# The experts' first layer: one native fp32 product replaced by three fp32r products on split operands

### What is the reference?

```python
gates = xf @ gate_w + gate_b                     # xf: 2048 x 128
scores, idx = jax.lax.top_k(gates, 2)
g = jax.nn.softmax(scores, axis=-1)
Wte = zeros((T, 8)).at[arange(T)[:, None], idx].add(g)
def body(acc, p):
    w1e, b1e, w2e, b2e, we = p                   # w1e: 128 x 512, w2e: 512 x 128
    h = jax.nn.gelu(xf @ w1e + b1e, approximate=False)
    y = h @ w2e + b2e
    return (acc + we[:, None] * y, None)
```

### What was edited?

Before, `hidden` made each of its four products once, with native fp32 operands: the weights in `wbuf`, the tokens in `xg_t`. After, each operand is split into a high part, which is the value written as fp32r, and a low part, which is the rest, also as fp32r. The product is the sum, in the same PSUM bank, of high x high, high weights x low tokens, and low weights x high tokens.

The splitting is new work. ACT writes the high weights, 128 x 512 (`w1_hi`), in `split_w1`, one tile ahead of its Gelu. DVE writes the high tokens (`xg_hi`, in the place of the copy to `xg_t`), the low weights, 128 x 512 (`w1_lo`), and the low tokens (`xg_lo`), all in `take_tokens`. `hidden` waits for `xg_lo` as it waited for `xg_t`. Each new buffer has two copies. `output` is as it was, and so is all DMA traffic.

```diff
+        def split_w1(n):
+            act.wait_ge(sem(f"w_landed{n % WB}"), 16 * (n // WB + 1))
+            if n >= 2:
+                act.wait_ge(sem("hid_done"), HC * (n - 1))
+            act.activation(w1_hi[n % 2][:, :], wbuf[n % WB][:, 0:HID], ACT.Copy).then_inc(sem("w1_high"), 1)
+
+        split_w1(0)
+        split_w1(1)
         for n in range(NT):
+            if 1 <= n < NT - 1:
+                split_w1(n + 1)
             act.wait_ge(sem(f"w_landed{n % WB}"), 16 * (n // WB + 1))
...
-            dve.tensor_copy(xg_t[n % 2][:, :], bank[6 + n % 2][:, 0:SLOT]).then_inc(sem("xg_t_ready"), 1)
+            dve.tensor_copy(xg_hi[n % 2][:, :], bank[6 + n % 2][:, 0:SLOT]).then_inc(sem("xg_split"), 1)
+            dve.wait_ge(sem("w1_high"), n + 1)
+            dve.tensor_tensor(w1_lo[n % 2][:, :], wbuf[n % WB][:, 0:HID], w1_hi[n % 2][:, :].bitcast(F32),
+                              ALU.subtract)
+            dve.wait_ge(sem("xg_split"), n + 1)
+            dve.tensor_tensor(xg_lo[n % 2][:, :], bank[6 + n % 2][:, 0:SLOT], xg_hi[n % 2][:, :].bitcast(F32),
+                              ALU.subtract).then_inc(sem("xg_t_ready"), 1)
...
-                mm(bank[ch][:, 0:SLOT],
-                   wbuf[n % WB][:, ch * P:(ch + 1) * P], xg_t[n % 2][:, :]).then_inc(sem("hid_done"), 1)
+                cs = slice(ch * P, (ch + 1) * P)
+                mm(bank[ch][:, 0:SLOT], w1_hi[n % 2][:, cs], xg_hi[n % 2][:, :], stop=False)
+                mm(bank[ch][:, 0:SLOT], w1_hi[n % 2][:, cs], xg_lo[n % 2][:, :], start=False, stop=False)
+                mm(bank[ch][:, 0:SLOT], w1_lo[n % 2][:, cs], xg_hi[n % 2][:, :], start=False)\
+                    .then_inc(sem("hid_done"), 1)
```

More of the change, by code:

```diff
@@ L290, in flamingo @@
         xg = [sb(f"xg{i}", [P, 2, ROW], scope=d) for i in range(4)]
-        xg_t = [sb(f"xg_t{i}", [P, SLOT], scope=d) for i in range(2)]
+        xg_hi = [sb(f"xg_hi{i}", [P, SLOT], F32R, d) for i in range(2)]
+        xg_lo = [sb(f"xg_lo{i}", [P, SLOT], F32R, d) for i in range(2)]
+        w1_hi = [sb(f"w1_hi{i}", [P, HID], F32R, d) for i in range(2)]
+        w1_lo = [sb(f"w1_lo{i}", [P, HID], F32R, d) for i in range(2)]
         hid = [sb(f"hid{i}", [P, HC, SLOT], scope=d) for i in range(2)]
@@ L498, in _ @@
                 rstd_of(LN1 + k + 1, mv1[:, BT * k:BT * k + BT, :], var_eps[k % 2], rstd1[:, BT * k:BT * k + BT], BT)
-            pool.memset(we_pad[:, :, :], 0.0).then_inc(sem("we_pad_set"), 1)
-            pool.wait_ge(sem("w_inv_set"), 1)
+            pool.memset(we_pad[:, :, :], 0.0).then_inc(sem("consts_set"), 1)
+            pool.wait_ge(sem("v_w"), 4)
             for k in range(2 * CH):
@@ L718, in _ @@
             skewed(act, step_a, BATCH, lag=2)
-            act.wait_ge(sem("consts_set"), 3)
+            act.wait_ge(sem("consts_set"), 4)
             act.activation(silu_first[:, :], magic[:, :], ACT.Silu)
@@ L725, in _ @@
             act.wait_ge(sem("xn2_t_ready"), BATCH)
-            act.wait_ge(sem("x_inv"), 1)
+            act.wait_ge(sem("v_sig"), 4)
             for k in range(NBLK):
@@ L745, in both_silu @@
                 silu_block(s1)
-            act.wait_ge(sem("gu_scaled"), 1)
+            act.wait_ge(sem("v_sig"), 5)
             paired(act, both_silu, NBLK)
-            act.wait_ge(sem("h_inv"), 1)
+            act.wait_ge(sem("v_sig"), 7)
             for k in range(NBLK):
@@ L889, in ffn_scales @@
                 dve.wait_ge(sem("v_w"), 3)
[L890 removed]
+                dve.reciprocal(w_inv[:, 0:7], w_scale[:, 0:7]).then_inc(sem("v_w"), 1)
                 dve.tensor_scalar(sd_row[:, :], ident[:, :], w_scale[:, 6:7], None, ALU.mult)\
[L892 removed]
+                   .then_inc(sem("v_w"), 1)
             def norm(out, src, par, i):
@@ L1005, in _ @@
             dve.wait_ge(sem("v_sig"), 3)
-            dve.reciprocal(smalls[:, 1:2], smalls[:, 0:1]).then_inc(sem("x_inv"), 1)
+            dve.reciprocal(smalls[:, 1:2], smalls[:, 0:1]).then_inc(sem("v_sig"), 1)
             dve.tensor_scalar(gu_scale[:, :], w_scale[:, 0:6], smalls[:, 0:1], None, ALU.mult)\
-               .then_inc(sem("gu_scaled"), 1)
+               .then_inc(sem("v_sig"), 1)
             for k in range(NBLK):
@@ L1042, in _ @@
             dve.wait_ge(sem("v_zeroed"), 3)
-            dve.wait_ge(sem("gu_scaled"), 1)
+            dve.wait_ge(sem("v_sig"), 5)
             paired(dve, products, NBLK)
@@ L1050, in _ @@
                .then_inc(sem("v_sig"), 1)
-            dve.wait_ge(sem("v_sig"), 4)
-            dve.reciprocal(smalls[:, 3:4], smalls[:, 2:3]).then_inc(sem("h_inv"), 1)
+            dve.wait_ge(sem("v_sig"), 6)
+            dve.reciprocal(smalls[:, 3:4], smalls[:, 2:3]).then_inc(sem("v_sig"), 1)
             dve.tensor_scalar(smalls[:, 4:5], smalls[:, 2:3], tg[:, 2:3], None, ALU.mult).then_inc(sem("v_sig"), 1)
-            dve.wait_ge(sem("v_sig"), 5)
+            dve.wait_ge(sem("v_sig"), 8)
             dve.wait_ge(sem("sd_spread"), 1)
-            dve.tensor_scalar(sd_all[:, :], bank[7][:, 0:DM], smalls[:, 4:5], None, ALU.mult).then_inc(sem("sd_set"), 1)
+            dve.tensor_scalar(sd_all[:, :], bank[7][:, 0:DM], smalls[:, 4:5], None, ALU.mult).then_inc(sem("v_sig"), 1)
             def round_h(k):
@@ L1082, in scale_down @@
                 if k == 0:
-                    dve.wait_ge(sem("sd_set"), 1)
+                    dve.wait_ge(sem("v_sig"), 9)
                 else:
@@ L1371, in mm @@
                 return pe.matmul(out, lhsT, rhs, start=start, stop=stop, **kw)
-            pe.wait_ge(sem("ident_set"), 1)
+            pe.wait_ge(sem("p_zero"), 5)
             def step_a(s):
@@ L1453, in _ @@
             ins.then_inc(sem("ffn_w_turned"), 1)
-            pe.wait_ge(sem("sd_diag"), 1)
-            pe.wait_ge(sem("consts_set"), 4)
+            pe.wait_ge(sem("v_w"), 5)
+            pe.wait_ge(sem("consts_set"), 5)
             pe.wait_ge(sem("xn2_t_ready"), BATCH)
```

12 lines of the change are left out of this document (6 added, 6 removed).

### What did one profiled run look like?

One profiled execution on the slowest core, in us unless ns is written; L12 is line 12 of the kernel. 1 busy time (PEld: TensorE's weight loads), 2 busy tenths in 40 slices (PEclk: granted clock), 3 DMA queues, 4 the chain that ended last, 5 costly groups with the idle time before them and its releaser, 6 DMA issues.

```text
span 431.4 us, 7415 instructions
## 1 busy us (share of the span) xinstructions
PE 314.6 (73%) x2347; PEld 255.4 (59%) x2347; DVE 259.7 (60%) x836; ACT 197.0 (46%) x394; POOL 162.0 (38%) x285
## 2 busy tenths in 40 slices
PE   2478885442577899999999998941079999999400
PEld 1367774112335678878887786631059999999400
DVE  5647886698865879798888987344022222222152
ACT  1136663557524666656666565611034444444100
POOL 4241111711726010331635436447304454455522
PEclk9969996575555999999999999975569999999955
DMA  7336644552100111011111110001725778875071
GB/s 195 135 122 243 271 148 67 67 103 59 27 9 2 36 34 25 20 25 24 43 29 46 28 37 20 8 25 51 246 63 178 227 235 239 236 236 169 37 237 55
DMA packets 30618, 43.76 MB, mean 101 GB/s; under 512 B 5075, under 2 KB 24086, under 8 KB 30198
## 3 DMA queue, kind: packets, MB, share of 16 engines
q1 hardware_dynamic: 25798, 35.71, 29.0%
q0 software_dynamic: 3008, 6.23, 4.5%
q10 hardware_dynamic: 1776, 1.38, 1.0%
HBM read 21.99 MB, written 15.01 MB: 86 GB/s over the span
## 4 chain that ended last, share of the span: by engine, by line
PE 39%; issue 18%; POOL 17%; DVE 14%; DMA 7%; ACT 2%; DVEq 1%; SPq 0%; POOLq 0%; ACTq 0%
PE bank L1371 35%; POOL y_rows L642 10%; DMA k_all<-k_hi 3%; DVE nmax L1149 2%; POOL sorted_rows L595 2%; POOL k_all L311 2%; DVE x L1342 2%; DMA sorted_rows<-token_row,place 1%; DMA y_in<-y_rows 1%; DVE xn L896 1%; POOL x L536 1%; PE bank L1609 1%; PE bank L1397 1%; DVE q_st L1169 1%; DMA x<-in_x 1%
## 5 line engine op out<-in xcount | busy, mean ns | idle before, releaser
L816 ACT ACTIVATE probs<-bank 128x512 f32<-128x512 f32 x128 | 71.0, 596 | 40.2 <-PE bank L1371 40.0
L1149 DVE TENSOR_REDUCE nmax<-bank 128x2 f32<-128x512 f32 x128 | 82.2, 682 | 7.9 <-PE bank L1371 7.1
L831 ACT ACTIVATE hid<-bank,wbuf 128x256 f32<-128x256 f32 x92 | 39.6, 474 | 60.2 <-PE bank L1371 60.2
L642 POOL DMA_INDIRECT y_rows<-yout,to_row x46 | 44.0, 957 | 57.0 <-DVE yout L1331 49.6
L1371 PE MATMUL bank<-q_st,k_quad 128*128 128x256 f32 x256 | 55.6, 306 | 0.7 <-ACT probs L816 0.7
L1371 PE MATMUL bank<-k_quad,q_st 128*128 128x256 f32 x256 | 53.7, 297 | 2.9 <-DVE nmax L1149 1.8
L1371 PEld LDWEIGHTS bank<-q_st,k_quad 128*128 128x128 f32 x256 | 38.2, 190 | 14.3 <-ACT probs L816 8.7
L1371 PE MATMUL bank<-xg_t,wbuf 128*128 128x256 f32 x184 | 45.5, 392 | 1.2 <-DVE xg_t L1315 0.6
L1371 PE MATMUL bank<-wbuf,hid 128*128 128x128 f32 x368 | 44.7, 275 | 0.0
L1371 PEld LDWEIGHTS bank<-k_quad,q_st 128*128 128x128 f32 x256 | 40.7, 198 | 5.2 <-DVE nmax L1149 2.7
L1371 PEld LDWEIGHTS bank<-wbuf,hid 128*128 128x128 f32 x368 | 42.9, 192 | 0.1
(11 more groups left out here) (226 smaller groups left out, 602.3 us busy)
## 6 DMA issues: line engine op xcount, KB each, us to landing
wbuf<-in_moe_pack SPq DMA_DIRECT2D x23, 578.0 KB, 4.1
sorted_rows<-zeros SPq DMA_DIRECT2D x15, 572.0 KB, 4.2
k_quad<-k_all SPq DMA_DIRECT2D x64, 48.0 KB
xg<-sorted_rows SPq DMA_DIRECT2D x23, 132.0 KB, 3.5
ctx_in<-in_ctx SPq DMA_DIRECT2D x8, 128.0 KB, 3.0
x<-in_x SPq DMA_DIRECT2D x4, 256.0 KB, 4.6
k_all<-k_hi SPq DMA_DIRECT2D x16, 64.0 KB
k_all<-k_lo SPq DMA_DIRECT2D x16, 64.0 KB
```

What stands on the lines that cost most here:

```text
L642: pool.indirect_dma_start(out=y_rows[:, :], out_offset=bass.IndirectOffsetOnAxis(ap=to_row[n % 4][:, i:i + 1], axis=0), in_=yout[n % 3][:, ...
L816: act.activation(probs[quad % 2][:, j, :, :], bank[2 + j % 2][:, :] .rearrange("p (r s) -> p r s", r=2), ACT.Exp, scale=SC1)\
L831: act.activation(hid[n % 2][:, ch, :], bank[ch][:, 0:SLOT], ACT.Gelu, bias=wbuf[n % WB][:, B1P + ch:B1P + ch + 1]).then_inc(sem("gelued"), 1)
L1149: dve.tensor_reduce(nmax[m.par][:, gp, qt, :, j], bank[QUERY_BANKS[u % 3]][:, :].rearrange("p (r s) -> p r s", r=2), AX.X, ALU.max, negate ...
```

### What were the times without the change?

| | us |
|---|---|
| median of three runs | 432.61 |
| the profiled execution | 433.37 |
| its span, from the first to the last instruction | 431.4 |
| PE busy | 314.6 |
| DVE busy | 259.7 |
| ACT busy | 197.0 |
| POOL busy | 162.0 |

### What did the forecast say?

PE was taken to set the pace of the experts' tiles. Steady gain -4.9, late loads +2.5, start +0.5 and end -0.3 summed to -2.2 us, taking the median from 432.61 to 430.4 us; range 427.0 to 436.0.

### Did it help?

The edit saved 1.0% of the run time.

The changed kernel takes **428.77 us** (median of 13 runs, 425.71 to 431.66) where the kernel before takes 432.85 (13 runs, 431.57 to 434.27). The ratio is 0.990, 95% interval 0.987 to 0.993: 4.1 us less, with an interval of 3.2 to 5.5. The forecast was 2.2 us less, 430.4, so it lies 1.6 above the result and the result lies within the range. In the rows buffer numbers are left out, so `w_hi` and `w_lo` are `w1_hi` and `w1_lo`.

The account below looks back on a forecast made before the run.

Parts of the forecast that it names:

- steady gain: Experts' tiles 4 to 22: 18 tiles at 3.46 us instead of 3.73, 4.9 us gained before late loads are counted.
- PE's tile: One expert tile on PE: products 1.45, transposes 0.21, second layer 1.79 us; 3.45 in all, 0.28 less than before.
- rival D: First-layer products: weights not loaded under them, costing 0.55 us a tile, 12 us in all, 444 us; chance 0.03.
- The loop: Waits from a freed weight buffer through load and splits to the next `weigh`: 2.82 + L (transfer time) over two tiles.
- PE without gaps: Sign in the experts' stage: no gaps at 3.45 us a tile would mean a longer loop than thought.
- Late loads: Four weight loads of 5.0 to 5.5 us, each late by 0.9 to 1.4; 2.5 us lost, between 0 and 4.7.
- Start: Experts' first tiles: low parts delay tiles 0 and 1, shorter products win some back; 0.5 us lost at tile 4.
- then -0.8: Experts' start: tiles 1 to 4 win 0.28 us each, 0.8 in all, after tile 1's products begin 1.3 later.
- End and semaphores: The last tile's products give 0.3 us back; the merged semaphore counters cost nothing.
- A: Weight transfers stay out of the way: no late loads, L 3.9, a product 0.108 us; 426.0 us, chance 0.12.
- B: Weight loads become the bound: L grows to 5.2, 4.01 us a tile, slower at 437.8 us; chance 0.17.
- C: DVE's low weights and POOL's scatter preparation block each other: 0.25 us more a tile, 434.9 us; chance 0.07.

Follow-up runs that it names:

- e12: Changed kernel with three weight buffers instead of four, tile 3's weights loaded behind its rows: 491.81 us in one run.
- e5: Changed kernel plus 56 unused products on PE ahead of the experts' first token transposes: 429.49 us, ratio 0.990 to the kernel before.
- e7: Changed kernel with the low weights of tiles 0 and 1 made ahead of their token copies on DVE: 429.11 us, ratio 0.988 to the kernel before.
- e9: Changed kernel plus 56 unused PE products and eight more that wait for the sorted rows: 428.89 us, ratio 0.988 to the kernel before.
- e4: Kernel before with only the change's merged semaphore counters, native products and no splits: 433.77 us, ratio 1.001 to the kernel before.
- e2: Changed kernel with all splits made, but PE doing the native product of unsplit weights: 434.86 us, ratio 1.003 to the kernel before.
- e3: Changed kernel with three products from stale high weights, only tiles 0 and 1 split, no low parts: 427.11 us, ratio 0.985 to the kernel before.
- e6: Kernel before plus 56 unused products on PE ahead of the experts' first token transposes: 433.01 us, ratio 0.997 to the kernel before.
- e1: Changed kernel with six weight buffers instead of four: 427.20 us, ratio 0.987 to the kernel before.
- e8: Changed kernel with six weight buffers, 56 unused PE products and early low weights of tiles 0 and 1: 428.55 us, ratio 0.988 to the kernel before.
- e10: Kernel before plus 56 unused PE products and eight more that wait for the sorted rows: 430.09 us, ratio 0.994 to the kernel before.
- e11: Changed kernel with six weight buffers, early low weights, 56 unused products and eight waiting for sorted rows: 424.98 us, ratio 0.984 to the kernel before.

### Why the prediction came near

The sign and the order of the size were right, and so was the mechanism: PE's shorter tile, limited by loads that close a loop. That the total came within 1.6 us is in part luck: the steady gain was put 0.4 too low and the late loads 1.1 too high, while the start, in the one trace, cost 1.2 more than forecast. Term by term:

- **PE's tile.** 3.45 forecast, 3.44 measured. Products 1.51 instead of 1.45, since the first takes 0.20 and only the others 0.12, and the second layer 1.71 instead of 1.79; the two errors cancel. A product behind products of its own kind costs 0.12, as the earlier trace rows had it, so rival D was wrong. (Its own price was low too: twelve loads of 0.197 are 2.36, so 0.63 a tile, not 0.55.) By the Trainium skill, FP8 and Floating Point Precision, section TensorE Precision Notes, a true FP32 product is four passes; the estimate of 1.30 that the prediction worked out from it does not agree with the trace, which has 1.51.
- **The loop.** Forecast 2.82 + L, measured 2.59 + L (e12). The two hand-offs between engines that I put at 0.10 each don't add up like that: from the load's landing to ACT there is none left over, and from `w_hi` to `w_lo` it is 0.66 for 0.72; the other 0.07 are overlaps of DVE's short operations. At L = 4.1 the loop is 3.35 us a tile, so PE sets the pace, not the loop; the loop decides from L = 2 x 3.44 - 2.59 = 4.29. So the steady gain without late loads is not 4.9 but 67.22 - 61.88 = 5.3. The sign that the prediction named for this, PE without gaps, came; its reading there, "the loop is longer than I think", should say shorter.
- **Late loads.** Forecast +2.5, between 0 and 4.7. Four traces with four buffers, three products and all splits (after, e5, e7, e9) stand 0.6, 1.2, 1.2 and 2.6 above the 61.88 of six buffers: 1.4 at the mean. The mechanism holds in single tiles: a load of 5.21 is 0.92 above 4.29 and cost 0.94; one of 4.55 is 0.26 above and cost 0.34. In the one pair of neighbours seen the second cost little, 0.16. Two things were too large: the lateness of each load, counted from 4.1 where 4.29 is the limit, and the number of late loads: of loads of 5 us or more two of these traces have none, one has one and one has three, where I counted four. (By the prediction's own terms the span for this is 427.9 to 432.6, not 428.0 to 432.8.)
- **Start.** Forecast +0.5, measured +1.7 in the profiled pair. The parts up to tile 1's products were right: tile 0's products 0.94 later (forecast 0.94), 2.69 long (2.9), tile 1's products 1.0 later than in the kernel before (1.3). The step that failed is the one behind: "then -0.8" was +0.7, since tile 1 ran at half clock (2.70 us from its products to the next transposes, in the kernel before 1.80). "The granted clock should stay 1.00 from tile 1 on" was wrong. Nor is it shown that the splits make the rise late: e4 has it as late without them. Between kernels with equal rise the start costs 1.9 for splits alone (e2 against before) and nothing for the whole change (after against e4).
- **End and semaphores.** Forecast -0.3 and 0, measured -0.2 (one pair of traces) and 0 within 0.3%.
- **Rivals.** A was right in that late loads cost less, wrong in a product of 0.108. B would need loads of 2 x 3.73 - 2.59 = 4.9 us throughout; the median was 4.2, though e3 shows that a row of nine loads can be longer than that. C: `w_lo` took 0.68 to 0.70 in all 23 tiles, also where POOL's indirect DMA ran beside it (327.89 and 327.91 above). The operation of the earlier trace rows that the prediction took for a single case was slow twice, 1.43 and 1.42 us, each time beside a POOL TENSOR_TENSOR of 128 x 512 that took 1.26 us (from 420.75 and 422.09). The Trainium skill, SBUF — State Buffer, section SBUF: two separate sides, tells of a lock on the ports that a DVE operation with two SBUF inputs shares with a GpSimd operation that reads SBUF. Those two instructions agree with it; beside indirect DMAs it does not show.

Summed anew: -5.3 + 1.4 (0.6 to 2.6), a start between 0 and +1.7 by where the clock rises, and -0.2 make -4.1 to -2.4 at the mean of the late loads. The measured -4.1 (-5.5 to -3.2) lies at the end where the start costs nothing. Which rises of the clock the 13 runs had isn't known, since only one of them has a trace; this remainder of up to 1.7 us stays open.

### What carries over to other kernels?

Where work is inserted between a load and the instruction that frees a buffer, add up the loop that closes over the buffers and divide by the number of tiles that it spans; that told here from which transfer time on the buffers count, to 0.2 us in 2.8. Where the loop lies close to the engine's own pace (here 3.35 and 3.44 us a tile), give it more buffers before the speed of the engine is judged: two more took away every late load in three traces. And read an engine's start-up separately from its steady stage: at half clock the new and the old product differ by other amounts, and one trace shows only one of the places at which the clock may rise.

### What was not expected of the hardware?

- The granted clock reached 1.00 between 4.2 and 8.8 us after the first product of this stage (ten traces that began it at half clock; e12, with three buffers, is an eleventh, at 9.1). Three kernels with native products had the early rise (before, e2, e6: 4.2 to 4.6), a fourth the late one (e4: 8.4), and all six with three products the late one (after, e1, e3, e5, e7, e8: 7.7 to 8.8), as has e12. The early rises came before tile 1's products began, the late ones 2.9 to 4.7 us after. PE's first unbroken run, tile 0's products and the next transposes, is 4.2 us in the kernel before, and in e4 too, and 3.3 in the changed one. Whether the fp32r products bring the late rise or chance does, one execution of each doesn't settle; if they do, the 1.7 us at the start are a price of the change.
- After the 56 unused products PE was idle from 308.3 to 308.7 on, and the clock was still 1.00 at 312.0 (e5, e6, e8). In e9 it fell in the middle of running products instead, behind idle stretches that were shorter (0.99 us ahead of the transposes and 1.54 behind them). In e10 (0.96 and 0.61) and e11 (1.06 and 1.07), with nearly the same work, it didn't fall. Whether the longer second stretch did it, the runs don't tell.
- Coming earlier to a stage need not end earlier: e4 reached the experts 2.0 us before the kernel before and stood 0.2 us ahead at T4 (329.39 and 329.55).
